# Routing weights on 128 rows instead of 64 in the expert part of an attention and mixture-of-experts layer

### What is the reference?

```python
x = x + ga * attention(layernorm(x) * (1 + ca) + sa)      # 4 x 1024 tokens, 128 wide, 8 heads
h = layernorm(x) * (1 + cb) + sb
# expert part: 32 experts of inner width 64, the best 8 of each token, and a shared expert
aff = sigmoid(h @ Wr + br)
top_v, top_i = top_k(aff, 8)
top_w = top_v / (sum(top_v) + 1e-9)                       # w_full: top_w at top_i, 0 elsewhere
gate = silu(einsum('th,ehi->eti', h, Wg) + bg)
up = einsum('th,ehi->eti', h, Wu) + bu
down = einsum('eti,eih->eth', gate * up, Wd) + bd
routed = einsum('te,eth->th', w_full, down)
x = x + gb * (shared(h) + routed)
```

### What does the change do?

The routing weights are laid out three times (high part on rows 0 to 31, low part on rows 32 to 63, a third copy that stays high on rows 64 to 95) with zeros on rows 96 to 127. The down biases are laid out likewise, as high, high and low, so that one matmul gives all three products. The selection matrix of the spreading matmul keeps its 64 rows and gets 64 rows of zeros, which GpSimd writes once. The matmuls and the transposes use 128 rows, or 128 columns, where they used 64.

```diff
--- before.py
+++ after.py
@@ -166,9 +166,8 @@
         b2 = sb("b2", [P, 2, UNITS])
         wr = sb("wr", [P, EXPERTS])
         br_rows = sb("br_rows", [P, EXPERTS])
-        bd2 = sb("bd2", [2 * EXPERTS, P])
-        bd_h = sb("bd_h", [2 * EXPERTS, P], F32R)
-        bd_l = sb("bd_l", [2 * EXPERTS, P], F32R)
+        bd3 = sb("bd3", [P, P])
+        bd_hhl = sb("bd_hhl", [P, P], F32R)
         bds = sb("bds", [P, 1])
         gate_bds = sb("gate_bds", [P, 1])
         cT = sb("cT", [P, 4, BATCH])
@@ -179,7 +178,7 @@
         top_sum = sb("top_sum", [P, BLOCKS])
         top_eps = sb("top_eps", [P, BLOCKS])
         top_inv = sb("top_inv", [P, BLOCKS])
-        weight2 = sb("weight2", [P, BLOCKS, 2 * EXPERTS])
+        weight4 = sb("weight4", [P, BLOCKS, P])
         ln_mod = sb("ln_mod", [P, 2])
 
 
@@ -197,9 +196,9 @@
         lg, aff, rest, chosen = [routing[:, j] for j in range(4)]
         x2T = hT[:, :].rearrange("p (r t) -> p r t", r=2)
         x2T_hl = hT_hl[:, :, :].rearrange("p a (r t) -> p a r t", r=2)
-        weightT = v_hl[0:2 * EXPERTS, 0, :].rearrange("p (r t) -> p r t", r=2)
+        weightT = v_hl[:, 0, :].rearrange("p (r t) -> p r t", r=2)
         pick_raw = [wq[0:2 * EXPERTS, :, :], wo[0:2 * EXPERTS, :, :]]
-        pick = qT_hl[0:2 * EXPERTS, :, :].rearrange("p a (u n) -> p (a u) n", n=P)
+        pick = qT_hl[:, :, :].rearrange("p a (u n) -> p (a u) n", n=P)
 
 
         turned = [psum("turned0", [P, HALF]), psum("turned1", [P, HALF])]
@@ -277,6 +276,7 @@
         bd_high = sem("bd_high")
         bd_split = sem("bd_split")
         pick_done = sem("pick_done")
+        spare_zero = sem("spare_zero")
         ln2_step = sem("ln2_step")
         rstd2_done = sem("rstd2_done")
         xn2_done = sem("xn2_done")
@@ -367,8 +367,8 @@
             sp.dma_start(bds[:], bd_s).then_inc(ffn_in, 16)
             sp.dma_start(wr[:], Wr).then_inc(ffn_in, 16)
             sp.dma_start(br_rows[:], br.rearrange("(a e) -> a e", a=1).broadcast_to([P, EXPERTS])).then_inc(ffn_in, 16)
-            sp.dma_start(bd2[0:EXPERTS, :], bd).then_inc(ffn_in, 16)
-            sp.dma_start(bd2[EXPERTS:, :], bd).then_inc(ffn_in, 16)
+            for k in range(3):
+                sp.dma_start(bd3[k * EXPERTS:(k + 1) * EXPERTS, :], bd).then_inc(ffn_in, 16)
 
             sp.wait_ge(wq_split, BATCH * HEADS)
             sp.wait_ge(q_split, CREDIT + BATCH * HEADS * 2)
@@ -381,7 +381,7 @@
             sp.wait_ge(stored, 16 * BATCH * TILES)
 
         ATTN_IN = 16 * 7
-        FFN_IN = 16 * 15
+        FFN_IN = 16 * 16
 
         @block.gpsimd
         def _(pool):
@@ -512,13 +512,16 @@
                 prepare(b + 1)
             heads(BATCH - 1)
 
+            pool.wait_ge(score_mm, BLOCKS * BATCH * HEADS)
+            pool.memset(f32(pick), 0.0).then_inc(pick_done, 1)
             pool.wait_ge(ffn_in, FFN_IN)
             rstd2(0, BLOCKS)
             split_x2(0, 0)
             pool.wait_ge(pick_loaded, 32)
+            pool.wait_ge(pick_done, 1)
             for k in range(2):
-                pool.tensor_scalar(pick[:, k * HEADS:(k + 1) * HEADS, :], pick_raw[k], 1.0, 1.0, ALU.mult, ALU.mult)\
-                    .then_inc(pick_done, 1)
+                pool.tensor_scalar(pick[0:2 * EXPERTS, k * HEADS:(k + 1) * HEADS, :], pick_raw[k], 1.0, 1.0,
+                                   ALU.mult, ALU.mult).then_inc(pick_done, 1)
 
             tile_body(0, 0, True)
             with pool.Fori(0, BATCH - 2) as b:
@@ -535,6 +538,8 @@
             dve.sem_inc(o_split, CREDIT)
             dve.sem_inc(x1_done, CREDIT)
 
+            dve.memset(weight4[:, :, 3 * EXPERTS:], 0.0)
+            dve.memset(bd3[3 * EXPERTS:, :], 0.0).then_inc(spare_zero, 1)
             dve.memset(w3[:, 0:2, PAIRS, INNER:], 0.0)
             dve.memset(w3[INNER:, 2, PAIRS, :], 0.0)
             dve.memset(b2[INNER:, :, PAIRS:UNITS], 0.0).then_inc(padded, 1)
@@ -792,24 +797,25 @@
                 if u == 0:
                     dve.wait_ge(route_step, b * 4 + 4)
                 for k in range(4 * u, 4 * u + 4):
-                    last = dve.tensor_scalar(weight2[:, k, :].rearrange("p (c e) -> p c e", c=2),
-                                             chosen[:, k:k + 1, :].broadcast_to([P, 2, EXPERTS]),
+                    last = dve.tensor_scalar(weight4[:, k, 0:3 * EXPERTS].rearrange("p (c e) -> p c e", c=3),
+                                             chosen[:, k:k + 1, :].broadcast_to([P, 3, EXPERTS]),
                                              top_inv[:, k:k + 1], None, ALU.mult)
                 last.then_inc(weight_done, 1)
 
             def split_weight(t, r, bank=misc_ps):
                 dve.wait_ge(weight_high, t + 1)
-                dve.tensor_tensor(weightT[EXPERTS:, r, :], bank[EXPERTS:2 * EXPERTS, :],
-                                  f32(weightT[EXPERTS:, r, :]), ALU.subtract).then_inc(weight_split, 1)
+                dve.tensor_tensor(weightT[EXPERTS:2 * EXPERTS, r, :], bank[EXPERTS:2 * EXPERTS, :],
+                                  f32(weightT[EXPERTS:2 * EXPERTS, r, :]), ALU.subtract).then_inc(weight_split, 1)
 
             def prepare_tile(step):
 
                 if step == 0:
                     dve.wait_ge(ffn_in, FFN_IN)
-                    dve.memset(f32(bd_l[:]), 0.0)
-                    dve.tensor_copy(bd_h[:], bd2[:]).then_inc(bd_high, 1)
+                    dve.wait_ge(spare_zero, 1)
+                    dve.tensor_copy(bd_hhl[:], bd3[:]).then_inc(bd_high, 1)
                     dve.wait_ge(bd_high, 1)
-                    dve.tensor_tensor(bd_l[0:EXPERTS, :], bd2[0:EXPERTS, :], f32(bd_h[0:EXPERTS, :]), ALU.subtract)\
+                    lows = slice(2 * EXPERTS, 3 * EXPERTS)
+                    dve.tensor_tensor(bd_hhl[lows, :], bd3[lows, :], f32(bd_hhl[lows, :]), ALU.subtract)\
                         .then_inc(bd_split, 1)
                     stats2(0, 0, BLOCKS)
                 elif step == 1:
@@ -1029,7 +1035,7 @@
 
             def high_weight(t, r, bank=misc_ps):
                 act.wait_ge(weight_turned, t + 1)
-                act.activation(weightT[:, r, :], bank[0:2 * EXPERTS, :], ACT.Copy).then_inc(weight_high, 1)
+                act.activation(weightT[:, r, :], bank[:], ACT.Copy).then_inc(weight_high, 1)
 
             def high_weights(p):
                 for k in split_next(p):
@@ -1290,9 +1296,9 @@
 
             def turn_weights(b, u, bank=misc_ps):
 
-                wait_apart(pe, pool_setup, 4, (weight_done, 2 * b + 1 + u))
+                wait_apart(pe, spare_zero, 1, (weight_done, 2 * b + 1 + u))
                 for k in range(4):
-                    mm = pe.transpose(bank[0:2 * EXPERTS, P * k:P * (k + 1)], weight2[:, 4 * u + k, :], eye[:])
+                    mm = pe.transpose(bank[:, P * k:P * (k + 1)], weight4[:, 4 * u + k, :], eye[:])
                 mm.then_inc(weight_turned, 1)
 
             def up_gate(t, g, p, q, r):
@@ -1316,8 +1322,7 @@
             def down(t, g, p, q):
                 if p == 0:
                     pe.wait_ge(y2_done, t + 1)
-                    pe.matmul(acc_ps[:], bd_h[:], weightT[:, q, :], start=True, stop=False)
-                    pe.matmul(acc_ps[:], bd_l[:], weightT[:, q, :], start=False, stop=False)
+                    pe.matmul(acc_ps[:], bd_hhl[:], weightT[:, q, :], start=True, stop=False)
                 pe.wait_ge(act_split, CREDIT + g + 1)
                 mm = split3(pe, acc_ps[:], hl(w3_hl, 2, p), [act_hl[:, a, slot(p), :] for a in (HI, LO)],
                             first=False, last=(p == PAIRS)).then_inc(down_mm, 1)
@@ -1359,7 +1364,7 @@
             heads(BATCH - 1)
             turn_row(BATCH - 1, True, False)
 
-            pe.wait_ge(pick_done, 2)
+            pe.wait_ge(pick_done, 3)
             pe.wait_ge(bd_split, 1)
             pe.wait_ge(x1_done, CREDIT + 2 * BATCH)
             for p in range(LAG + 1):
```

### What does the profiler show before the change?

How to read it: one execution, slowest core, us unless ns; L and a number is a source line. 1 busy time by engine, 2 the same in 40 slices (tenths; PEclk the granted TensorE clock), 3 DMA queues, 4 the chain that set the end, 5 groups by cost and what they waited for, 6 DMA issues and landing times.

```text
span 1156.5 us, 21038 instructions
## 1 busy us (share of the span) xinstructions
PE 1114.5 (96%) x5820; PEld 846.1 (73%) x5820; DVE 810.6 (70%) x1799; ACT 649.0 (56%) x1328; POOL 539.9 (47%) x606
## 2 busy tenths in 40 slices
PE   4999999999999999999999999989999999999998
PEld 3777777787887778778777878756666666666665
DVE  5777777777777677777677777767666576566554
ACT  2566665566665466666456666545555454454443
POOL 4444543544443444443444444246445455454444
PEclk9999999999999999999999999989999999999999
DMA  8000000000000000000000000000000000000000
GB/s 265 2 0 0 0 0 1 1 0 0 0 0 0 0 0 0 0 0 0 0 1 0 0 0 17 3 1 1 10 1 9 10 0 9 0 10 10 1 10 9
DMA packets 12693, 10.73 MB, mean 9 GB/s; under 512 B 2032, under 2 KB 11760, under 8 KB 12272
## 3 DMA queue, kind: packets, MB, share of 16 engines
q1 hardware_dynamic: 12656, 10.28, 2.9%
HBM read 8.18 MB, written 2.10 MB: 9 GB/s over the span
## 4 chain that ended last, share of the span: by engine, by line
PE 83%; DVE 8%; issue 4%; ACT 2%; POOL 1%; DMA 1%; SPq 0%; ACTq 0%; POOLq 0%; DVEq 0%
PE mixed L330 22%; PE scores L330 12%; PE turned L1166 10%; PE turned L330 9%; PE scores L1155 6%; PE scores L1152 6%; PE scores L1156 5%; PE scores L1313 5%; PE project L330 5%; DVE nmax L564 3%; PE scores L1154 1%; ACT probs L939 1%; DVE pT_hl L582 1%; DMA qT<-in_L_attn_Wo_dram 1%; DVE yT L661 1%
## 5 line engine op out<-in xcount | busy, mean ns | idle before, releaser
L330 PE MATMUL mixed<-pT_hl,v_hl 128*128 128x512 f32 (+3 forms) x1152 | 288.4, 367 | 0.9 <-DVE pT_hl L582 0.8
L947 ACT ACTIVATE pT_hl<-turned 128x512 fp32r<-128x512 f32 (+3 forms) x384 | 187.5, 490 | 167.6 <-PE turned L1166 167.6
L494 POOL TENSOR_TENSOR pT_hl<-probs,pT_hl 128x512 fp32r<-128x512 f32 x136 | 175.3, 1289 | 192.3 <-ACT pT_hl L1043 192.3
L423 POOL TENSOR_SCALAR probs<-probs,rtotal 128x512 f32<-128x512 f32 (+6 forms) x224 | 165.5, 743 | 186.1 <-DVE rtotal L569 186.1
L582 DVE TENSOR_TENSOR pT_hl<-turned,pT_hl 128x512 fp32r<-128x512 f32 (+3 forms) x384 | 209.1, 551 | 46.5 <-ACT pT_hl L947 40.7
L564 DVE TENSOR_REDUCE nmax<-scores 128x1 f32<-128x512 f32 (+7 forms) x256 | 192.3, 753 | 68.6 <-PE scores L1156 68.5
L939 ACT ACTIVATE probs<-scores,nmax 128x512 f32<-128x512 f32 (+7 forms) x256 | 189.4, 740 | 81.4 <-DVE nmax L564 81.4
L1166 PE MATMUL turned<-eye,probs 128*128 128x128 f32 x1152 | 189.1, 278 | 6.2 <-DVE probs L575 2.0
L330 PEld LDWEIGHTS mixed<-pT_hl,v_hl 128*128 128x128 f32 x1152 | 178.4, 190 | 22.2 <-DVE pT_hl L582 9.1
L850 DVE SCALAR_TENSOR_TENSOR probs<-scores,b,probs 128x512 f32<-128x512 f32 x128 | 95.9, 749 | 131.2 <-PE scores L330 127.9
L1064 ACT ACTIVATE probs<-turned,b 128x512 f32<-128x512 f32 x136 | 93.5, 687 | 154.8 <-PE turned L330 152.4
(11 more groups left out here) (139 smaller groups left out, 1439.2 us busy)
## 6 DMA issues: line engine op xcount, KB each, us to landing
x<-in_L_attn_x_dram SPq DMA_DIRECT2D x4, 512.0 KB, 7.5
out_dram<-x SPq DMA_DIRECT2D x8, 256.0 KB, 2.3
w<-in_L_ffn_Wg_dram SPq DMA_DIRECT2D x1, 1024.0 KB, 6.8
w<-in_L_ffn_Wu_dram SPq DMA_DIRECT2D x1, 1024.0 KB, 7.1
w<-in_L_ffn_Wd_dram SPq DMA_DIRECT2D x1, 1024.0 KB, 8.8
wq<-in_L_attn_Wq_dram SPq DMA_DIRECT2D x1, 512.0 KB, 5.3
peT<-in_pe_dram SPq DMA_DIRECT2D x1, 512.0 KB, 5.4
qT<-in_L_attn_Wo_dram SPq DMA_DIRECT2D x1, 512.0 KB, 6.6
```

The source lines that it names most:

```text
L330: mm = pe.matmul(to, left[a], right[c], start=first and n == 0, stop=last and n == 2)
L423: pool.tensor_scalar(probs[:, at], probs[:, at], rtotal[:, i:i + 1], 1.0, ALU.mult, ALU.mult)\
L494: pool.tensor_tensor(act_hl[:, LO, z, :], hf[:, r, :], f32(act_hl[:, HI, z, :]), ALU.subtract)\
L947: act.activation(pT_hl[:, HI, s % RING, at], turned[s % 2][:, at], ACT.Copy).then_inc(p_high, 1)
```

### What were the times without the change?

| | |
|---|---|
| time, median of 3 runs | 1158.19 us (1158.18 to 1160.91) |
| span of the profiled execution | 1156.5 us |
| TensorE matmul busy | 1114.5 us, 96% |
| VectorE busy | 810.6 us, 70% |
| ScalarE busy | 649.0 us, 56% |
| GpSimd busy | 539.9 us, 47% |
| mean granted TensorE clock | 0.997 |
| chain that ended last | TensorE 83%, VectorE 8%, issue 4% |

### What did the forecast say?

The prediction took TensorE to bound the expert part and summed 1158.2 - 59 (spreading matmul) - 3 (down biases) + 1 (transposes, layout) + 2 (VectorE bursts, weight splits) = 1099 us, range 1091 to 1113.

### Faster or slower?

The kernel now needs 3.4% less time.

| | before | changed |
|---|---|---|
| time, median | 1159.55 us (1158.18 to 1160.91, 4 runs) | 1120.28 us (1115.44 to 1123.11, 4 runs) |
| ratio to before, 95% interval | | 0.9664 (0.9641 to 0.9687) |
| span of the profiled execution | 1156.5 us | 1119.8 us |
| mean granted TensorE clock in it | 0.997 | 0.991 |

The kernel became 39 us faster. The predicted time was 1099 us with a range up to 1113; the measured one lies 21 us above the first and 7 above the second.

A forecast was written before the change was run, and what follows sets the result against it.

The forecast's parts named there:

- The bound: Expert part behind attention: TensorE busy for all of a 100 us stretch, VectorE 64, GpSimd 49; TensorE stays the bound.
- the rival: Spreading matmul: dear part bound to operand or bank, not height, so it stays; 4 us added, 1162 us; slower 0.02.
- The price of a change of height: Spreading matmul in 128 units: 0.73 us falls to 0.23, each loses 0.50 us, 0.46 as a mean; 59 us.
- The sign that it is the change and not the 64 rows: Down-bias matmuls: 496 ns behind 128-row work, 393 ns behind another 64-row one, so the price hangs on changing height.
- VectorE's routing bursts and the first tile's weight splits: Expert part: VectorE's 64 us fall into about 84, 76%; these may give back some 2 us.
- The clearing: Zeroing of the selection matrix: lies beside waits of idle engines; no term in the sum.
- The merged bias matmul: Down-bias pair becomes one plain matmul: saves about 0.4 us x 8 = 3 us.
- the wider transposes and layout: Wider transposes and weight layout: add about 1 us.

### Why the prediction named the right cause and a gain that was too large

The prediction was 1099 us; the kernel took 1120.3, against 1159.6 before. A unit here is gate, spreading matmul, up and down of one pair of experts on TensorE; a plain unit has nothing else in it. The height of a matmul is the number of rows that it uses.

The main cause of the measured outcome: the spreading matmul used 64 rows between matmuls of 128, and TensorE paid 0.39 us beyond the matmul's own 0.23 whenever the height changed there and back. Of the change's 39 us, 35 came back as loss when this matmul alone was put on 64 rows again (1155.3 us against 1120.3). With this matmul on 64 rows and issued twice in a row, the second cost only 0.21 to 0.23 us a unit. The two bias matmuls of 64 rows, one behind the other with different weights, cost 0.37 us beyond their own time for the pair. So the price lies in the two changes of height and not in the 64 rows.

- **The bound was read rightly for the kernel before.** TensorE was busy for all of a 100 us stretch (900 to 1000 us), so that what it saves goes into the time until another engine is late; in the changed kernel it was busy for 96.6. That the spreading matmul is dear for its bank or its operand was the rival. The bank and the order are unchanged and the operand has only more rows, and the price is gone.
- **The price of a change of height was mis-sized.** The prediction took 0.50 us from one unit of 2.81 us, softened to 0.46, and came to 59 us. That unit stood behind the transposes of the routing weights and kept their cost: it takes 2.40 now. The plain unit took 2.71 us before and 2.32 after: 0.39 x 128 = 50 us. This is 9 of the 21 us that were missing. The sign that it is the change and not the 64 rows was taken from two durations (496 ns for a 64-row bias matmul behind 128-row work, 393 behind another 64-row one). That was thin: the 128-row bias matmul lasts 480 ns too. By starts the two took 0.34 and 0.32 us. The conclusion came true, but this sign didn't carry it.
- **That VectorE's routing bursts and the first tile's weight splits may give back some 2 us was the step that failed worst.** They gave back about 14. The prediction argued from shares: VectorE 64 us of 100 before, 76% foreseen, 73% measured. But TensorE asks for the next tile's normalised rows and for the routing weights at fixed places of its order, and at the new pace of 2.32 us a unit VectorE had not made them. By unit lengths the rows cost 8.9 us (the units that turn them took 3.07 to 5.84 us, and 2.67 without the wait) and the weights 1.7 + 1.7 + 1.9 = 5.3 us; the kernel before had 1.6 us of such waits. The first tile lost 1.8 us more: 0.8 where the spreading matmul waited for VectorE to free its bank, and 1.0 in the unit behind the longest wait (2.6 us), with a granted clock of 0.58 from 790 to 793 us. Net some 14 us in place of 2. With the normalising one unit earlier, and not one instruction less, the kernel took 1110.3 us, 10 us less; VectorE was not full, it was late. That the same can be had for the weights was not tried.
- **The clearing was not beside idle engines.** GpSimd's writing of 128x2048 zeros (1.80 us) coincided with VectorE's scaling of 128x640 probabilities, which took 2.28 us in place of 0.55, and TensorE stood idle for 2.25 us behind it. With the clearing moved past this place the scaling took 0.55 us again and the expert part began 1.7 us sooner than in a kernel that clears at the old place and ran alike up to there. The prediction placed the clearing beside waits of idle engines and priced it at nothing; it didn't ask who works beside it. The Trainium skill, "SBUF — State Buffer", section "SBUF: two separate sides", says that VectorE and GpSimd share a pair of ports, held for a whole instruction by one of them when VectorE runs in a two-port mode. The trace agrees in that one held up the other: the scaling ended 0.35 us after the clearing, and two normalising instructions that lay under two GpSimd splits took 2.35 us in place of 0.60. Which mode VectorE ran in no run here shows.
- **The merged bias matmul brought more than foreseen.** The unit that holds it fell from 4.00 to 3.40 us with the spreading matmul still on 64 rows, 0.60 x 8 = 4.8 us in place of 3. It took away one matmul (0.23) and one change of height there and back (0.37).

The 1 us that the prediction put down for the wider transposes and layout does not show: the unit that turns the weights took 3.08 us both before and with only the spreading matmul back on 64 rows. The sum as it should have been: -50 - 5 + 14 + 2 = -39 us; measured -39. That it meets the number so closely is in part luck, since its terms come from one profiled execution each and runs of the changed kernel differ by more (1115.4 us at a granted clock of 0.998, 1121.6 at 0.991).

Why a change of height costs: the weight loads show where, in the kernel before. The load for the spreading matmul (64 rows) and the one after it (128 rows) each wait, with no releaser seen, and start together with their matmul (892.31 and 892.74), while a load between matmuls of one height starts 0.23 us ahead of its own, under the matmul before (the last line; its matmul starts at 893.55):

```profile
892.31 0.18 PEld L1313 LDWEIGHTS scores<-v_hl,qT_hl 64*128 64x128 f32 x1 [0.37 <-issue]
892.74 0.53 PEld L330 LDWEIGHTS scores<-hT_hl,arena 128*128 128x128 f32 x3 [0.25 <-issue]
893.32 0.66 PEld L330 LDWEIGHTS mixed<-pT_hl,arena 128*128 128x128 f32 x3
```

In the changed kernel both loads start ahead:

```profile
885.22 0.19 PEld L1319 LDWEIGHTS scores<-v_hl,qT_hl 128*128 128x128 f32 x1
885.45 0.65 PEld L330 LDWEIGHTS scores<-hT_hl,arena 128*128 128x128 f32 x3
```

Here the matmuls start at 885.45 and 885.67. The two uncovered loads, 0.18 and about 0.19 us (an estimate from the length of a 128-row load in these rows), would make up nearly all of the 0.39; this is read from the traces, not isolated by a run. The Trainium skill, "TensorE: Matmul & The Clock Gate", section "The mechanism", says in its list of what overlaps that a weight load does so with matmuls in flight only when the row group differs. These rows show otherwise: loads between matmuls of the same 128 rows overlap, and those at a change of height don't. The measurement decides. The same section also says that a load can be pulled ahead when it targets the background weight buffer, and the loads that start 0.23 us ahead would fit that; no run shows where a load goes.

### What carries over to other kernels?

In a stream of full-height matmuls, look at the start-to-start times around each matmul that uses fewer rows; fill the rows with zeros if it stands alone, or put the short ones next to each other. Tried here are only 64 rows against 128, with 512 columns. When the bounding engine gets faster, don't ask whether the others still have time on average; list the places where it waits for a result that is made once in a while, and see how far ahead that was ready at the old pace. Before work is put into an engine's idle time, look at what VectorE and GpSimd do at that moment beside each other.

### What did the runs show of the hardware?

- A 64-row matmul of 512 fp32r columns costs 0.21 to 0.23 us behind another one, as much as a 128-row one; alone between 128-row ones it adds 0.39 us beyond that, and a pair of them with different weights adds 0.37 for both. Half the rows save nothing.
- A GpSimd instruction that only writes (a memset of 1.80 us) holds up a VectorE instruction beside it, which took 2.28 us in place of 0.55, the same in all four profiled executions in which the two met. By the trace the VectorE one began 0.13 us earlier, but spans on GpSimd are rough, so which began first is not shown.
- A VectorE operation on 128x4 elements took 0.96 us beside a GpSimd split, and 0.17 us on 128x8 elements with no split beside it. In the timeline of the changed kernel the long one ends with GpSimd's split, and not before:

```profile
744.42 0.17 DVE L755 TENSOR_SCALAR var_eps<-mv 128x8 f32<-128x8 f32 x1
...
870.43 1.29 POOL L494 TENSOR_TENSOR pT_hl<-probs,pT_hl 128x512 fp32r<-128x512 f32 x1 [1.02 <-ACT pT_hl L1049]
...
870.79 0.96 DVE L755 TENSOR_SCALAR var_eps<-mv 128x4 f32<-128x4 f32 x1
```
